# The bias of the aggregated kernels written by ScalarE, and x and the output's bias added by two DMAs in a row

**Profiler page.** How to read it: one execution, slowest core, us unless ns; L and a number is a source line. 1 busy time by engine, 2 the same in 40 slices (tenths; PEclk the granted TensorE clock), 3 DMA queues, 4 the chain that set the end, 5 groups by cost and what they waited for, 6 DMA issues and landing times.

```text
span 973.2 us, 18968 instructions
## 1 busy us (share of the span) xinstructions
PE 949.5 (98%) x6697; PEld 942.8 (97%) x6697; DVE 701.9 (72%) x1561; ACT 331.6 (34%) x663; POOL 90.6 (9%) x134
## 2 busy tenths in 40 slices
PE   6889999999999999999999999999999999999997
PEld 4879999999999999999999999999999999999996
DVE  4886767777776877676777777687767677777775
ACT  5442333333333333233333333333323333333331
POOL 0200101010010101010101001010101010100110
PEclk9989999999999999999999999999999999999998
DMA  5444344443435344434444343434443444434334
GB/s 207 169 137 126 102 119 106 112 111 110 128 92 132 89 109 116 126 98 121 106 111 114 110 124 95 132 89 109 117 126 97 123 102 112 116 110 123 97 88 109
DMA packets 35084, 112.45 MB, mean 116 GB/s; under 512 B 13024, under 2 KB 13280, under 8 KB 30464
## 3 DMA queue, kind: packets, MB, share of 16 engines
q1 hardware_dynamic: 25856, 78.73, 21.9%
q0 software_dynamic: 9216, 33.56, 20.9%
HBM read 76.56 MB, written 35.65 MB: 115 GB/s over the span
## 4 chain that ended last, share of the span: by engine, by line
PE 93%; DVE 3%; DMA 2%; ACT 1%; issue 1%; DVEq 0%; SPq 0%; ACTq 0%
PE ps L380 24%; PE ps L382 24%; PE ps L384 24%; PE ps L428 9%; PE ps L406 3%; PE ps L405 3%; PE ps L407 3%; DVE w_lo L911 1%; PE ps L441 1%; DMA result<-x_sb 1%; ACT w_hi L628 1%; DVE w_stage L915 1%; DMA w_stage<-in_wide 1%; PE ps L444 0%; DVE b_stage L915 0%
## 5 line engine op out<-in xcount | busy, mean ns | idle before, releaser
L380 PE MATMUL ps<-w_hi,x_hi 128*128 128x290 f32 x1792 | 540.3, 301 | 9.1 <-ACT sum L608 4.9
L382 PE MATMUL ps<-w_lo,x_hi 128*128 128x290 f32 x1792 | 535.4, 299 | 0.0
L384 PE MATMUL ps<-w_hi,x_lo 128*128 128x290 f32 x1792 | 533.9, 298 | 0.0
L380 PEld LDWEIGHTS ps<-w_hi,x_hi 128*128 128x128 f32 x1792 | 340.9, 190 | 13.2 <-issue 8.7
L382 PEld LDWEIGHTS ps<-w_lo,x_hi 128*128 128x128 f32 x1792 | 341.1, 190 | 0.0
L384 PEld LDWEIGHTS ps<-w_hi,x_lo 128*128 128x128 f32 x1792 | 340.9, 190 | 0.0
L593 ACT CAST x_hi<-xT_sb 128x512 fp32r<-128x512 f32 x192 | 119.1, 622 | 193.5 <-DVE xT_sb L831 169.8
L815 DVE TENSOR_TENSOR x_lo<-xT_sb,x_hi 128x512 fp32r<-128x512 f32 x192 | 131.3, 686 | 37.0 <-ACT x_hi L593 37.0
L792 POOL DMA_DIRECT2D x_sb<-in_x x64 | 56.4, 882 | 524.8 <-DVE x_sb L905 524.6
L891 DVE TENSOR_TENSOR hwT_lo<-ps,hwT_hi 128x128 fp32r<-128x128 f32 x64 | 18.6, 291 | 99.9 <-ACT hwT_hi L605 98.6
L834 DVE TENSOR_TENSOR sum<-ps,sum 128x580 f32<-128x580 f32 x96 | 72.6, 756 | 16.1 <-PE ps L384 16.1
(11 more groups left out here) (85 smaller groups left out, 896.2 us busy)
## 6 DMA issues: line engine op xcount, KB each, us to landing
x_sb<-in_x POOLq DMA_DIRECT2D x64, 512.0 KB, 5.4
result<-x_sb SPq DMA_DIRECT2D x64, 512.0 KB, 2.7
xT_sb<-in_xT SPq DMA_DIRECT2D x31, 1024.0 KB, 4.8
w_stage<-in_wide SPq DMA_DIRECT2D x3, 1160.0 KB, 5.6
agg_w_rows<-agg_w SPq DMA_DIRECT2D x1, 2048.0 KB, 8.4
mix<-agg_w_rows SPq DMA_DIRECT2D x124, 16.0 KB, 4.0
w_stage<-in_wide SPq DMA_DIRECT2D x2, 580.0 KB, 7.3
b_stage<-in_wide SPq DMA_DIRECT2D x1, 1160.0 KB, 13.4
```

Of the source, the lines that this page charges most:

```text
L380: nc.tensor.matmul(dst, x_hi[:, s, rows], w_hi[:, w, c, cols], start=first, stop=False, skip_group_check=True)
L382: nc.tensor.matmul(dst, x_hi[:, s, rows], w_lo[:, w, c, cols], start=False, stop=False, skip_group_check=True)
L384: mm = nc.tensor.matmul(dst, x_lo[:, s, rows], w_hi[:, w, c, cols], start=False, stop=last, skip_group_check=True)
```

**Starting point.**

| | before |
|---|---|
| time, median of 3 runs | 974.55 us (974.25 to 975.5) |
| profiled execution, time / span | 974.85 us / 973.2 us |
| TensorE matmul, busy | 949.5 us (98%) |
| VectorE, busy | 701.9 us (72%) |
| ScalarE, busy | 331.6 us (34%) |
| GpSimd, busy | 90.6 us (9%) |
| bias pass on VectorE (L905) | 64 times, 1279 ns each, 81.8 us |
| add of x by DMA (L792) | 64 times, 512 KB each, landing 5.4 us after issue (median) |
| store of a tile (L316) | 64 times, 512 KB each, landing 2.7 us after issue (median) |
| longest wait in TensorE's list | L380 for ScalarE's save, 4.9 us in 3 events |
| share of the chain that ended last | PE 93%, DVE 3%, DMA 2%, ACT 1% |

**Computes.**

```python
att = softmax(h @ W2 + b2)                      # h: two GELU layers on cond_128
agg_w = einsum('bk,koi->boi', att, weight)
agg_b = att @ bias_k
y = einsum('boi,bih->boh', agg_w, x) + agg_b[:, :, None]
...
logits = y @ W_router.T                         # 8 experts, top 2, weights renormalised
h = einsum('nd,erd->ner', y, A) * combine[:, :, None]
out = y @ W_base.T + b_base + 2.0 * einsum('ner,eor->no', h, B)
return x + out
```

**Modification.** VectorE's pass `put_biases` goes. ScalarE writes agg_b times the column sums into the residual's place (`put_bias`), at other points of its order of work, and it waits there for the store of the unit before. The output's bias is no longer loaded once into `bias_out`; for each tile a second DMA of GpSimd's queue adds it from DRAM, one row repeated on 128 partitions (`add_bias`). It is issued when the add of x has landed. GpSimd's order changes with it: the low part of a side's mixing kernel (`mix_low`) stands behind a wait for an add of x. `result` waits for two landings per tile in place of one. The diff, without the hunks that only drop declarations or repeat these edits:

```diff
@@ -336,7 +334,6 @@
             load_first_mix(0)
             load_first_mix(1)
             sp.dma_start(agg_w_dram.rearrange("(b i) o -> b (i o)", b=BATCH), agg_w[:]).then_inc(agg_w_out, 16)
-            sp.dma_start(bias_out[:], b_base.partition_broadcast(P)).then_inc(bias_out_in, 16)
             sp.wait_ge(t_made, T_AT[T3])
             sp.wait_ge(w_lo_done, SPLIT_AT[B22])
             sp.dma_start(w_stage[:, 1, :], wide_blocks[2]).then_inc(b21_in, 16)
...
@@ -599,6 +596,11 @@
             def gate(u, side):
                 act.wait_ge(routed, tile_no(u, side) * ROUTE_STEPS + 4)
                 nc.scalar.activation(ratio[:], top_gap[:], ACT.Exp).then_inc(ratio_done, 1)
+
+            def put_bias(u, side):
+
+                nc.scalar.activation(x_sb[:, side, :], col_sum[:, AR:WIDE], ACT.Copy,
+                                     scale=agg_b[:, bass.ds(tile_no(u, side), 1)]).then_inc(biased, 1)
 
             def hwT_high(u, side):
                 act.wait_ge(hwT_mm, tile_no(u, side) + 1)
...
@@ -705,6 +707,9 @@
             act.wait_ge(product_mm, FIRST_AT["S3"])
             x_high("A11")
             x_high("A12")
+            act.wait_ge(b_lo_done, 1)
+            put_bias(0, 0)
+            put_bias(0, 1)
 
             def unit(u, par):
                 a, b = accumulators(par)
...
@@ -731,13 +736,17 @@
                 act.wait_ge(product_mm, count(u, "S1"))
                 save(sum3, b, p5_saved)
                 hwT_high(u - 1, 1)
+                act.wait_ge(stored[0], u * 16)
                 z11_high(u)
+                put_bias(u, 0)
                 act.wait_ge(xT_in, u * 16 + 16)
                 act.wait_ge(product_mm, count(u, "S3"))
                 x_high("A11")
                 z12_high(u)
                 act.wait_ge(product_mm, count(u, "S4"))
+                act.wait_ge(stored[1], u * 16)
                 x_high("A12")
+                put_bias(u, 1)
 
             units(act, unit)
             u = LAST
...
@@ -791,22 +804,32 @@
                 pool.wait_ge(biased, t + 1)
                 pool.dma_start(x_sb[:, side, :], x_tiles[t], accum_op=ALU.add).then_inc(x_in[side], 16)
 
+            def add_bias(u, side):
+
+                pool.dma_start(x_sb[:, side, :], b_base.partition_broadcast(P), accum_op=ALU.add
+                               ).then_inc(x_in[side], 16)
+
             for side in range(2):
                 mix_low(0, side)
             add_x(0, 0)
+            pool.wait_ge(x_in[0], 16)
+            add_bias(0, 0)
             add_x(0, 1)
 
             def unit(u, par):
+                pool.wait_ge(x_in[1], u * 32 - 16)
                 mix_low(u, 0)
+                add_bias(u - 1, 1)
+                add_x(u, 0)
+                pool.wait_ge(x_in[0], u * 32 + 16)
                 mix_low(u, 1)
-                add_x(u, 0)
+                add_bias(u, 0)
                 add_x(u, 1)
 
             units(pool, unit)
-            for side in range(2):
-                mix_low(LAST, side)
-            for side in range(2):
-                add_x(LAST, side)
+            unit(LAST, 1)
+            pool.wait_ge(x_in[1], LAST * 32 + 16)
+            add_bias(LAST, 1)
 
         @block.vector
         def _(dve):
...
@@ -892,19 +915,13 @@
 
             def result(u, side):
                 t = tile_no(u, side)
-                dve.wait_ge(x_in[side], u * 16 + 16)
+                dve.wait_ge(x_in[side], u * 32 + 32)
                 dve.wait_ge(out_mm, t + 1)
                 res, at = out_columns(0)
                 nc.vector.tensor_tensor(x_sb[:, side, res], ps[:, O_BANK, at], x_sb[:, side, res], ALU.add)
                 rest = x_sb[:, side, res.stop:D].rearrange("p (k n) -> p k n", k=2)
                 nc.vector.tensor_tensor(rest, ps[:, O_BANK + 1:O_BANK + 3, out_columns(1)[1]], rest,
                                         ALU.add).then_inc(out_done, 1)
-
-            def put_biases(u, side):
-
-                nc.vector.scalar_tensor_tensor(x_sb[:, side, :], col_sum[:, AR:WIDE],
-                                               agg_b[:, bass.ds(tile_no(u, side), 1)], bias_out[:], ALU.mult, ALU.add
-                                               ).then_inc(biased, 1)
 
             def split_weight(n, at, stage, js=slice(0, CHUNKS)):
                 dve.wait_ge(w_hi_done, at)
...
@@ -1020,9 +1033,7 @@
                 x_low(u, "A22")
                 route(u - 1, 1)
                 hwT_low(u - 1, 1)
-                dve.wait_ge(stored[0], u * 16)
                 z11_low(u)
-                put_biases(u, 0)
                 dve.wait_ge(p5_saved, u + 1)
                 dve.wait_ge(product_mm, count(u, "S3"))
                 add_acc(sum3, a, z22_summed)
...
@@ -1037,9 +1048,7 @@
                 z12_low(u)
                 x_low(u + 1, "A12")
                 dve.wait_ge(x_lo_done, count(u + 1, "A11"))
-                dve.wait_ge(stored[1], u * 16)
                 make_s2(u + 1)
-                put_biases(u, 1)
 
             units(dve, unit)
             u = LAST
...
@@ -1075,13 +1082,11 @@
             route(u, 0)
             z22_low(u)
             hwT_low(u, 0)
-            dve.wait_ge(stored[1], u * 16)
-            put_biases(u, 1)
             z21_low(u, a)
             route(u, 1, LAST_BANKS[0])
             hwT_low(u, 1)
             result(u, 0)
-            dve.wait_ge(x_in[1], u * 16 + 16)
+            dve.wait_ge(x_in[1], u * 32 + 32)
             dve.wait_ge(out_mm, tile_no(u, 1) + 1)
             for k in range(PIECES):
                 res, at = out_columns(k)
```

More of the change, by code:

```diff
@@ L164, in build @@
         b_lo = sb("b_lo", [P, D], F32R)
-        bias_out = sb("bias_out", [P, D])
         ar = sb("ar", [P, AR])
@@ L184, in build @@
         bT_in = sem("bT_in")
-        bias_out_in = sem("bias_out_in")
         zeroed = sem("zeroed")
@@ L998, in _ @@
             make_s2(1)
[L999 to L1002, removed]
             def unit(u, par):
```

**Forecast.** TensorE, 98% busy, was taken as the bound. At the end, bias written at 962.58, x issued at 962.96 and landed at 968.4, output's bias at 973.8, plus handover tenths: 974.55 + 5.3 = 979.9 us, range 978.2 to 982.8.

**Outcome.** The edit cost 0.57% of the run time.

The kernel takes 980.22 us after the change (979.04 to 981.29, 4 runs) against 974.40 us before it in the same comparison: a ratio of 1.0057, 95% interval 1.0040 to 1.0074. It is slower by about 5.8 us. The experiments are set against 15 further runs of the kernel before (median 973.96 us); one of them took 1871 us and stays out of the ratios.

The account below looks back on a forecast made before the run.

Parts of the forecast that it names:

- Nothing won in the units: Over 64 tiles: 82 us of bias passes freed on VectorE lie off the path and buy nothing, TensorE being 98% busy.
- Nothing lost in the units: Mid-run: ScalarE, 34% busy, can take 64 passes of about 1.05 us; two adds of 5.4 us fit in over 15 us.
- The risk that the prediction named: ScalarE's new wait for the store, ahead of a cast TensorE's next unit needs; counted in the range's upper side, 982.8 us.
- The sum at the end: Last tile: the final sum with the residual waits for the second DMA add, about 5.1 us later than 968.70 us.
- The bias pass: Last tile: ScalarE writes the bias behind its last wide cast, ending at 961.53 us; 1.05 us more gives 962.58.
- The handover from the bias to the add of x: Last tile: the add of x is issued 0.38 us behind the bias, at 962.96 us.
- The add of x: Last tile: DMA add of x into the residual's place, landing 5.4 us after its issue, at 968.4 us.
- The second handover: Last tile: some tenths of a us between the landing of x and GpSimd's issue of the next add.
- The second add: Last tile: broadcast add of the output's bias, assumed to cost what x costs, 5.4 us, landing at 973.8 us.
- The way to the other side: Last tile: adds landing in 2.7 us would finish at 968.4, before TensorE; time stays 974.6 us. Chance within 0.2%: 0.06.

**Why the prediction was right, and where its sizes were off.**

**The main cause.** The kernel is 5.8 us slower (980.22 us against 974.40) because the last tile's residual now needs two DMA adds one after the other, x and then the output's bias, at a place where no matrix work is left to hide the second. With the second add left out for that one tile the changed kernel took 974.02 us, against 973.96 for the kernel before in the same comparison; with one such add put into the kernel before, for that tile alone, it took 978.88. In the trace the last sum begins at 974.51 us, released by the DMA of the output's bias, where TensorE released it at 968.70 before.

**Nothing won in the units: right.** The prediction held that the 82 us of bias passes taken off VectorE buy nothing, since TensorE is busy 98% of the span and hardly waits. VectorE's busy time fell from 701.9 to 635.2 us, and TensorE's waits from 90 us on stayed the same: three, of 2.6 us in all, before and after.

**Nothing lost in the units: right.** ScalarE has room for the passes (34% busy before, 41% after), and in the middle of the run the second add is issued at 497.99 us for a sum at 508.24 that still waits for TensorE. The risk that the prediction named, ScalarE's wait for a store ahead of a cast, is there: 44.2 us in 29 waits. It doesn't reach TensorE, but together with the bias passes it uses up most of what ScalarE had to spare: ahead of its next cast of a matrix product, ScalarE waited for TensorE 31 times, 78.8 us in all, before, and 18 times, 5.8 us, after. The first tile is an exception: its sum waits 1.8 us for the second add, and 3.1 us in the trace of the kernel that lacks the last tile's second add, where TensorE then waits 0.7 us for that sum. That all of it together costs nothing that can be measured is shown by the 974.02 us of that kernel.

**The sum at the end: right in its links, off in its sizes.** Predicted was 979.9 us, measured 980.22. The prediction added up a bias pass of ScalarE behind its last wide cast, the handover to GpSimd, the add of x, a second handover and the second add. The bias pass was put at 1.05 us from a cast of the same shape. It took 1.15, but its record begins 0.11 us before that of the cast ends, so it added 1.04. The handover from the bias to the add of x was put at 0.38 us and took 963.60 - 963.30 = 0.30. The add of x, put at 5.4 us, took 5.6. The second handover, put at some tenths (0.2 in the sum), took 969.64 - 963.60 - 5.6 = 0.4. The second add was put at 5.4 us, as long as that of x, and took 4.84, at the low end of the 4.8 to 6.0 us that the 64 second adds of that trace took. With one such add put into the kernel before, it took 6.5, and with the bias pass moved ahead of the last wide cast, 6.0. From the start of that cast to the last sum the prediction's links come to 13.1 us and the trace's to 12.90, so these errors nearly cancel. The cast itself began 0.72 us later than before (961.61 against 960.89), which the prediction had at nothing; in the kernel before with one add put in behind it, it began at 960.23, so executions alone differ by about that much. The closeness of the total is partly luck.

**The way to the other side.** The prediction said that adds as fast as the stores (2.7 us) would hide the second transfer. No add was that fast at the end of any trace: they took 4.8 to 6.5 us.

**ScalarE's part.** Writing the bias behind ScalarE's last cast starts the chain later: the add of x is issued 1.99 us after that cast begins, against 961.40 - 960.89 = 0.51 before. This alone uses up the slack that the single add had: before, it landed at 961.40 + 5.4 = 966.8, 1.9 us ahead of the sum, and with one add for the last tile the sum waits for it, at 968.89. It costs nothing that the time shows (974.02 us). With the second add behind it, writing the bias ahead of the cast brought 1.06 us, in the traces, of the 2.03 by which the chain began earlier, and a time of 978.43 us, 4.5 over the kernel before in place of 5.8; the intervals of these two overlap.

**Why the two adds stand in a row.** Each add into the residual's place waits for the landing of the one before. The Trainium skill, "DMA: Bandwidth & Descriptors", section "Rules for kernel authors", says that an accumulating DMA reads its destination and writes it later, that another write landing in between is lost, and that one should wait for the earlier DMA's semaphore. No run here issued the two without the wait, so nothing here shows it.

**What to carry to other kernels.**

A transfer that is free in the units of a pipelined loop need not be free in the last one, as here: follow the change through the last tile, where the work that hid it has run out. Adding up the links from the last producer to the last consumer, each from a row of the trace, gave the size to a fraction of a microsecond here, with the help of errors that nearly cancelled. Work freed on VectorE, for which TensorE did not wait in the units, brought nothing that can be measured, so its trade for a longer chain of transfers lost here, at the end.

**What the runs showed that I had not expected.**

A broadcast of one 4 KB row to 128 partitions, added in flight, is no slower than the add of 512 KB of x: 5.2 against 5.4 us in the median, with as many bytes written.

How long the second add takes varies by more than a microsecond. It landed in 4.8 us where the store of the tile before was issued 1.5 us ahead of it (968.16 against 969.64), and in 6.0 and 6.5 us where that store was issued 0.7 and 0.4 us behind it, with the bias pass moved ahead of the cast and with one add put into the kernel before. That the store is the reason isn't shown: the 64 second adds of the changed kernel took 4.8 to 6.0 us in one trace. Only the 6.5 lies outside that.

GpSimd's small subtraction (`mix_lo`, 128x128) slowed from 465 ns to 602 ns in the median, now that it starts on the landing of an add. It comes in two kinds: 0.80 us at 497.25, beside VectorE's pass that makes `z_lo` (496.96 to 497.72) and a store in flight, and 0.46 us at 506.22. It is off the path, and I have no run that tells which of the two slows it.

The last expert passes on TensorE differ between executions. Before, the three took 0.90, 1.06 and 1.06 us, with a granted clock of 0.55, close to the 1.2 GHz level, from 966 to 970 us; with one add for the last tile they took 0.73, 0.63 and 0.64 us, at a clock of 1.00, the 2.4 GHz level, in the same stretch, though the engine had idled 1.5 us ahead of the transpose before them in both.
